# Slot attention rebuilt on folded keys, with one more slot expert kept on chip

### What does this kernel compute?

```python
q = broadcast(slot_query, (32, 16, 256))            # 16 slots
o = q + _mha(q, x, x, d_Wq, d_bq, ..., d_Wo, d_bo)  # slots look at the 64 tokens, 16 heads of 16
h = _layernorm(o, e_ln_g, e_ln_b)                   # expert e owns slot e
u = silu(h[e] @ e_W1[e] + e_b1[e])                  # 256 -> 1024
g = silu(h[e] @ e_Wg[e] + e_bg[e])
o = o + (u * g) @ e_W2[e] + e_b2[e]                 # 1024 -> 256
out = _mha(x, o, o, c_Wq, c_bq, ..., c_Wo, c_bo)    # tokens look at the 16 slots
return x_before_the_block + out
```

### What was edited?

Four things change together.

1. **Folded keys.** With slot queries q, key weights W and x, the scores q(xW + b) are (qW')x + qb. `swiglu` now computes `qW'` once, next to its own work: PE transposes the key weights (`pW`), makes the slot queries (`pF`), and in body 0 multiplies them (`slot_scores_of_features`). ACT and DVE split the result and the two other weights there (`fold_high`, `fold_low`). In `slots`, 12 `mm3` matmuls give the scores directly; `pK`, `kT` and the separate score matmuls are gone. The constant `fold_c` (qb) is added with the maximum (`mc`), so the subtraction is two instructions.
2. **Own heads by pair products.** `pU` is made in pieces of 32 features by 32 pairs of head and slot, which hold two heads, instead of 128 by 128: 32 calls for 8. DVE then masks and adds two heads instead of eight.
3. **No copies.** PE transposes `g.x` directly. The queries are stored by POOL's queue from two buffers. `xh`, `xl`, `qT` and `vt` have two buffers each. All bodies of `slots` and all experts are written out, without loops.
4. **One more expert on chip.** `g.x1` is written to HBM during `swiglu` and its place lent to the up part of expert 14 (`LENT`). Eight used matrices of `w_small` hold the down parts of experts 14 and 13. The order is now 0, 1, 2, 3, 15, 14, 4, ... 13. Streamed are 10 up parts and 9 down parts. `tokens` loads `g.x1` back after its second query load, and POOL masks values once before it makes two residuals.

```diff
 def swiglu(nc, g, dr):
+    g.lent_up = g.x1[:, :, :].rearrange("p t n -> p (t n)")
+    g.lent_down = [g.w_small[:, 4 * n:4 * n + 4].rearrange("p w k n -> p (w k n)") for n in range(2)]
+    g.x1_home = dr.xs[0:T].rearrange("(p t) c -> p t c", p=P)
...
+        @block.sync
+        def _(sp):
+            sp.dma_start(slotT[:, :, :], dr.slotT).then_inc(sl_in, 16)
+            sp.dma_start(g.x1_home, g.x1[:, :, :]).then_inc(x1_out, 16)
+            sp.dma_start(g.lent_down[0], dr.w_slot[LENT, :, W2_AT:W_SLOT]).then_inc(g.lent_down_in[0], 16)
+            sp.wait_ge(x1_out, 16)
+            sp.dma_start(g.lent_up, dr.w_slot[LENT, :, 0:W2_AT]).then_inc(g.lent_up_in, 16)
...
+            def slot_scores_of_features():
+                pe.wait_ge(wk_sb, 1)
+                pe.wait_ge(sx_ok, 1)
+                for k in range(KD):
+                    for c in range(KD):
+                        nc.tensor.matmul(pW[:, k, c * P:(c + 1) * P], wkT[:, c, k * P:(k + 1) * P], sx[:, c, :, :].rearrange("p h s -> p (h s)"), start=True, stop=True)
+                for c in range(KD):
+                    last = nc.tensor.matmul(pF[:, 64 + c:65 + c], sx[:, c, :, :].rearrange("p h s -> p (h s)"), g.cols[:, COL_DBK, c:c + 1], start=True, stop=True)
+                last.then_inc(fold_ps, 1)
...
                     output(i, j - 1)
+                    if isinstance(i, int) and i == 0 and j == 2:
+                        slot_scores_of_features()
             turn(0)
+            turn_key_weights()
...
+                    if isinstance(i, int) and i == 1 and j < 3:
+                        fold_high(j)
...
+                if isinstance(i, int) and i == 1:
+                    for n in range(3):
+                        fold_low(n)
...
+LENT, HALF_LENT = NS - 2, NS - 3
+STREAMED = range(NRING, NS - 2)
+ORDER = tuple(range(NRING)) + (NS - 1, LENT) + tuple(STREAMED)
...
 def slots(nc, g, dr):
...
+        @block.gpsimd
+        def _(pool):
+            for i in range(NBODY):
+                pool.wait_ge(q_sb, KD * (i + 1))
+                pool.dma_start(dr.q[i:i + 1].rearrange("o p k n -> p (o k) n"), qT[i % 2][:, :, :]).then_inc(q_out[i % 2], 16)
...
+            for i in range(NBODY):
+                scores(i)
+                if i + 1 < NBODY:
+                    turn(i + 1)
+                queries(i)
+                if i > 0:
+                    end_turn(i - 1)
+                values(i)
+                if i > 0:
+                    end(i - 1)
+            end_turn(NBODY - 1)
+            end(NBODY - 1)
...
                         for b in range(2):
                             r = slice(b * S, (b + 1) * S)
-                            last = nc.tensor.matmul(pU[b][:, a, c, :, :].rearrange("p h s -> p (h s)"), vt[r, a, c * P:(c + 1) * P], pt[r, c, a, :], start=True, stop=True)
+                            for j in range(4):
+                                rows, at = slice(32 * j, 32 * j + 32), (c * 2 + a) * 32
+                                last = nc.tensor.matmul(pU[rows, b, at:at + 32], vt[i % 2][r, a, c * P + 32 * j:c * P + 32 * j + 32], pt[r, c, a, rows],
+                                                        start=True, stop=True, tile_position=(b * S, 32 * j))
...
 def slot_experts(nc, g, dr):
...
+            for e in STREAMED:
+                r, n = e % NRING, ORDER.index(e - NRING)
                 sp.wait_ge(a_ps, n + 1)
-                load_up(sp, g, dr, n - 1 + NRING, g.ring[r], g.up_in[r])
-                sp.wait_ge(y_ps, n + 1)
-                load_down(sp, g, dr, n - 1 + NRING, g.ring[r], g.down_in[r])
+                load_up(sp, g, dr, e, g.ring[r], g.up_in[r])
+                if e != HALF_LENT:
+                    sp.wait_ge(y_ps, n + 1)
+                    load_down(sp, g, dr, e, g.ring[r], g.down_in[r])
...
 def tokens(nc, g, dr):
...
+                if i == 1:
+                    sp.dma_start(g.x1[:, :, :], g.x1_home).then_inc(x1_in, 16)
...
+            masked_values(1)
+            pool.wait_ge(x1_in, 16)
             residual(0)
-            for i in range(1, NBODY):
+            residual(1)
+            for i in range(2, NBODY):
```

More of the change, by code:

```diff
@@ L1713, in slots @@
[L1713 to L1728 removed]
+        pU = ps("pU", [P, 2, 512])
+        m2_ok, x_ps, xh_ok, xl_ok, q_ps, q_sb, v_ps, v_sb = (sem(n) for n in ("m2_ok", "x_ps", "xh_ok", "xl_ok", "q_ps", "q_sb", "v_ps", "v_sb"))
@@ L1874, in body @@
+                nc.scalar.activation(vt[i % 2][:, :, :], pVt[:, :, :], ACT.Copy).then_inc(v_sb, 1)
+            high(0)
+            for i in range(NBODY):
+                if i + 1 < NBODY:
+                    high(i + 1)
+                exps(i)
+                if i > 0:
+                    weights(i - 1)
+                queries(i)
                 values(i)
-            high(0)
-            slot_queries()
-            bodies(act, body)
             weights(NBODY - 1)
@@ L1928, in _ @@
-            stationary()
-            bodies(dve, body)
             own_head(NBODY - 1)
```

454 lines of the change are left out of this document (221 added, 233 removed).

### What does the profiler show before the change?

One profiled execution on the slowest core, in us unless ns is written; L12 is line 12 of the kernel. 1 busy time (PEld: TensorE's weight loads), 2 busy tenths in 40 slices (PEclk: granted clock), 3 DMA queues, 4 the chain that ended last, 5 costly groups with the idle time before them and its releaser, 6 DMA issues. The chain is left out here.

```text
span 993.6 us, 20772 instructions
## 1 busy us (share of the span) xinstructions
PE 851.4 (86%) x8048; PEld 733.5 (74%) x8048; DVE 596.3 (60%) x913; ACT 545.2 (55%) x1005; POOL 186.2 (19%) x200
## 2 busy tenths in 40 slices
PE   5339999999999978999999849999979965867787
PEld 4239999999999856777788749999968842433354
DVE  3737777777777266877777644444436764221187
ACT  3219888888888245666666653333334422322264
POOL 0033344444443212343210000000000000000043
PEclk9559999999999998999999959999989976888799
DMA  8153677766675226432000000000059231999222
GB/s 315 46 212 123 235 253 255 254 232 224 238 255 183 87 87 152 87 65 39 2 2 2 2 0 1 1 1 0 1 190 395 105 137 51 418 424 427 98 76 75
DMA packets 71743, 142.83 MB, mean 144 GB/s; under 512 B 42744, under 2 KB 48376, under 8 KB 64360
## 3 DMA queue, kind: packets, MB, share of 16 engines
q1 hardware_dynamic: 65520, 127.25, 35.9%
q0 software_dynamic: 4528, 12.27, 3.8%
q10 hardware_dynamic: 1608, 2.12, 0.6%
HBM read 127.20 MB, written 12.32 MB: 140 GB/s over the span
## 5 line engine op out<-in xcount | busy, mean ns | idle before, releaser
L84 PE MATMUL moe_pH<-moe_hh,moew_wh 128*128 128x256 f32 x368 | 102.1, 277 | 0.9 <-DVE moe_hl L608 0.9
L85 PE MATMUL moe_pH<-moe_hh,moew_wl 128*128 128x256 f32 x368 | 101.8, 277 | 0.0
L86 PE MATMUL moe_pH<-moe_hl,moew_wh 128*128 128x256 f32 x368 | 101.7, 276 | 0.0
L608 DVE TENSOR_TENSOR moe_hl<-k_w_ff,moe_hh 128x512 fp32r<-128x512 f32 x92 | 63.7, 692 | 57.4 <-ACT moe_hh L570 57.3
L455 POOL DMA_INDIRECT results_of_experts<-k_w_ff,moew_place_of x46 | 65.0, 1414 | 149.9 <-DMA results_of_experts<-k_w_ff,moew_place_of 76.1
L561 ACT ACTIVATE k_w_ff<-moe_pH,moe_b 128x256 f32<-128x256 f32 x184 | 76.7, 468 | 25.2 <-PE moe_pH L86 25.0
L2268 POOL TENSOR_TENSOR tok_xb<-k_x,k_rows 128x512 f32<-128x512 f32 x8 | 11.2, 1400 | 405.8 <-POOLq L71 389.7
L84 PEld LDWEIGHTS moe_pH<-moe_hh,moew_wh 128*128 128x128 f32 x368 | 69.2, 188 | 1.4 <-DVE moe_hl L608 0.9
L85 PEld LDWEIGHTS moe_pH<-moe_hh,moew_wl 128*128 128x128 f32 x368 | 69.1, 188 | 0.0
L86 PEld LDWEIGHTS moe_pH<-moe_hl,moew_wh 128*128 128x128 f32 x368 | 69.1, 188 | 0.0
L463 POOL DMA_INDIRECT k_w_ff<-in_x_tm,moew_row_of x46 | 47.0, 1021 | 74.5 <-POOLq L71 51.9
(11 more groups left out here) (374 smaller groups left out, 2667.5 us busy)
## 6 DMA issues: line engine op xcount, KB each, us to landing
ring<-in_w_slot SPq DMA_DIRECT2D x11, 2048.0 KB, 18.3
k_x<-in_w SPq DMA_DIRECT2D x24, 512.0 KB, 7.0
k_x<-in_w SPq DMA_DIRECT2D x12, 1024.0 KB, 6.7
moew_raw<-in_w SPq DMA_DIRECT2D x22, 512.0 KB, 6.0
moew_raw<-in_w SPq DMA_DIRECT2D x11, 1024.0 KB, 7.1
ring<-in_w_slot SPq DMA_DIRECT2D x11, 1024.0 KB, 17.4
k_w_ff<-in_w_slot SPq DMA_DIRECT2D x4, 2048.0 KB, 15.1
attn_gat<-results_of_experts SPq DMA_DIRECT2D x16, 256.0 KB, 3.5
```

Source lines behind the costliest of these rows:

```text
L84: nc.tensor.matmul(out, ah, bh, start=start, stop=False)
L85: nc.tensor.matmul(out, al, bh, start=False, stop=False)
L86: return nc.tensor.matmul(out, ah, bl, start=False, stop=stop)
L608: v.tensor_tensor(hl[l][:, s, :], ht[l][:, s, :], f32(hh[l][:, s, :]), ALU.subtract).then_inc(hl_ok[l], 1)
```

### What were the times without the change?

| | us |
|---|---|
| three runs, median | 998.56 |
| the profiled execution | 995.69 |
| its span, first to last instruction | 993.6 |
| SwiGLU (578.8 to 730.1) | 151.3 |
| slot attention (730.1 to 810.2) | 80.1 |
| norm (810.2 to 831.1) | 20.9 |
| slot experts (831.1 to 934.7) | 103.6 |
| tokens (934.7 to 993.6) | 58.9 |

### What did the forecast say?

It took PE to bound the slot attention and the weight stream the slot experts. Slots through norm -18.0 (SwiGLU's +0.7 included), experts -12.0 and tokens +0.1 gave -29.9, from 998.56 to 968.7 us; range 960 to 979.

### Faster or slower?

Run time went down by 3.2%.

The changed kernel takes **966.69 us** (median of 4 runs, 960.97 to 970.31) where the kernel before takes 997.79 beside it (996.81 to 998.84). The ratio is 0.9683, with a 95% interval of 0.9631 to 0.9735: 31.1 us faster, where 968.7 in all was forecast (29.9 faster).

The account below looks back on a forecast made before the run.

Parts of the forecast that it names:

- SwiGLU: SwiGLU stage: key folding before the first body hidden by waits, added instructions in body 0 cost 0.7 us.
- Slot attention, start: Start of slot attention: without copies of x, first scores come at 733.0, 3.1 us earlier.
- Slot attention, body: One steady slot-attention body on PE: 6.7 us instead of 7.62, with seven such intervals counted.
- E: Slot results (pU) per body as 64 small instructions: 1.24 us, bounds 0.5 and 2.12.
- Covers: Slot-attention body: DVE needs about 4.6 of 6.7 us, the softmax chain is covered, waits for x vanish.
- Tail: From the last body's scores to the norm: 10.7 us, where before it is 16.8.
- Experts: Slot experts: earlier first load and fewer streamed bytes start the last expert at T + 79.9; stage ends 12.0 us earlier.
- A: Rival in pU: tile loads queue up; 975.7 us at 33 ns (chance 0.11), 993.6 at 68 ns (0.02).
- C: Rival in both slot stages: straight-line code arrives late, +65 us and 1033 at 2.7 us per fetch; chance 0.03.
- D: Rival in the experts: early start unused, only bytes count, 971.5 us; included in the forecast's chance of 0.73.
- B: Rival in slot attention: query stores through Pool land late, up to 8.2 us, 976.9 in all; chance 0.06.
- The total: Whole kernel: 29.9 us saved, 968.7 us from the median shown of 998.56.

Follow-up runs that it names:

- e5: Changed kernel with the small pU products of four bodies reordered, or issued twice in one body; 967.74 us in a single run.
- e9: Changed kernel plus spare matmuls where TensorE waits around the start of the slot attention; ratio 0.963 to the kernel before.
- e2: Changed kernel with the old slot results and own heads (16 products of 128 columns, reduce over 8 heads); 972.40 us.
- e1: Changed kernel with the old slot experts: extra expert first, no lent buffers, no save of x1, still unrolled; 976.39 us.
- e3: Changed kernel with lent buffers kept but the extra expert put first again; ratio 0.972 to the kernel before.
- e7: Changed kernel without lent buffers, but with the ring's experts still first; ratio 0.972 to the kernel before.
- e4: Kernel before with only the loops of slot attention and slot experts written out; 996.36 us against 997.88.
- e6: Changed kernel with queries stored from SyncE's queue between the ring loads instead of GpSimd's; ratio 0.972 to the kernel before.
- e11: Changed kernel with spare matmuls before SwiGLU, around the slots' start and in the norm, plus second up part requested before first down part; 954.46 us.

### Why was the prediction right?

*SwiGLU: size off.* +1.4 instead of +0.7. The folding ahead of the first body is free, as said: the first product starts 9.4 us after the stage in both kernels. The 12 instructions in body 0 take 1.26 us (611.78 to 613.04): the 8 wide ones take 0.11 us each, where they were costed at the 0.068 of pU's. These use all 128 rows and pU's 64; that this is the reason was not tested.

*Slot attention, start: right.* First scores 2.2 us after the stage begins (741.15 to 743.34), as reckoned; no wait for x.

*Slot attention, body: the step that failed is the term E.* It was taken at 1.24 us from a row at 19 ns an instruction and measured 0.68. Between the two bounds that were written down (0.5, if eight tiles work at once, and 2.12) the lower was the near one. (By its own words it should have been lower still: the same 2048 columns took 1.09 with two tiles at once, and a quarter of that is 0.27.) e5 shows an overlap that the price of another shape did not contain: 8.4 ns for an additional instruction. With the rest of a body, 5.31 instead of 5.45, this makes 5.99 instead of 6.7 and 4.3 us in the six steady intervals. A second error is in the first interval, which was counted as a full body plus 1.7 us of cold clock (8.4 in all) and took 6.1: body 0 has neither pT nor pU, and with the clock at 1.00 it is 4.74 us (e9). From first to last scores this gives 42.0 us where 48.6 were forecast, the whole of the 6.6 us by which the stage was underrated.

*Covers: right.* DVE was held to have spare time (4.6 of 6.7 forecast, 4.63 of 6.00 measured). e2 shows what that cover is worth: with the old own heads DVE fills the body, so a body could not have fallen below 6.6 us. The forecast had not looked at the change from this side.

*Tail: right in sum, by luck.* 10.6 us from the last scores to the norm, forecast 10.7. PE's part was shorter than forecast (E again), but the last gap before the norm is 1.82 us and not 0.9:

```profile
791.00 0.54 POOL L1808 DMA_DIRECT2D queries_of_tokens<-slots_qT  x1 [5.46 <-ACT slots_qT L1913]
...
795.95 0.43 DVE L2062 TENSOR_TENSOR norm_base<-k_slot_tm,k_rows 128x256 f32<-128x256 f32 x1 [1.82 <-PEq L71]
```

GpSimd waits for its last store to land before it joins the barrier, and the last two took 3.1 us in the median. Where this store leaves early against the rest (e2) or lands sooner (e5), the gap is 0.87 and 0.93 us. So the store is the likely cause, which no run isolates.

*Experts: right.* The start of the last up-projection at T + 79.8 (forecast 79.9) rests on the first load at T + 3.7 (3.9) and on the bytes. The corners e1, e3 and e7 show that both parts count. Almost all of the remaining 1.3 us is the tail, 10.6 instead of 11.7, which goes with the clock (0.82 instead of 0.65). The stream moved 401 GB/s over its 76.1 us, 412 forecast.

*Rivals.* A falls by e5 and C by e4, D by e3 and e7. B did not happen as a wait of ScalarE, but perhaps as the 0.9 us at the end of the stage; e6 shows that a queue with weights in it does exactly this, for 5.3 us.

*The total* was right to 2 us by luck, because two errors met: a forecast of the gain in the changed stages that was some 7 us too small, and a loss ahead of SwiGLU, 9.6 us in the profiled execution and about 6 in the medians, for which the forecast had no term. The median of before came from three runs within 2 us of each other; in the later comparisons the same kernel had runs from 994 to 1008 us. A term for what lies outside the changed stages was missing from the range.

### What carries over to other kernels?

Cost a matmul shape that the trace does not have by its own bound of overlap as well as by the nearest row, and ask which of the two it resembles. Where a product's form changes, follow its result to the engine that reads it: some 2 of the 5.5 us that the pair products were worth came from there. In a stream of weights, count two things only: when the first load can go, and how many bytes come before the last item that the compute engine must await. And look at the granted clock in the first microseconds after each wait of TensorE: filling a gap with spare matmuls paid where the clock was still up when they began (e9), and gave nothing before SwiGLU, where it had fallen already (e11).

### What did the runs show of the hardware?

- An additional small matmul instruction on a tile of 64 rows by 32 columns, 32 columns wide, costs 8.4 ns (0.54 us for 64, e5), and a group of 64 takes 10.6 ns each. The 64 by 64 tiles in the tokens stage take 19 ns each.
- The same code after the same waits (1.65 and 1.50 us) got the full clock back about 3 us after its first scores in one execution, 6 in another (second scores after 6.11 or 7.52 us). Filled gaps, with 0.89 us left at the barrier, kept it at 1.00.
- The routed experts, with gathers and scatters by indirect DMA, come to their last output matmul 5.5 us apart in two executions of the same program, and up to 9.5 us apart (335.4 to 344.9) in the fourteen executions here, whose code is the same up to there.
- A 256 KB store took 2.6 to 9.3 us to land on GpSimd's queue beside the ring loads (up to 10.3 in e9, where ScalarE waited 0.8 us for one), and up to 15.5 behind them on SP's.
